# Cross-attention and a mixture of experts on Trainium2: the experts' results are added into the output tensor itself

## The chip, the cores and the metric

The kernel runs on one core of one Trainium2 chip, written against the engines directly: TensorE (PE) for matrix products, VectorE (DVE), ScalarE (ACT), GpSimd (POOL), and SyncE (SP), which here only issues DMA transfers. All engines run at the same time and meet at semaphores. The metric is device time of the program in microseconds; what the host does with inputs and outputs is not in it.

## The reference

```python
x = x + xattn(layernorm(x), ctx)        # x: 2 x 1024 x 256, ctx: 2 x 77 x 256, 16 heads of 16
x = x + ffn(layernorm(x))
# ffn, for each of the 2048 tokens:
gate_scores = softmax(xf @ gate_w)                      # 8 experts
topk_scores, topk_idx = top_k(gate_scores, 2)           # and scaled to sum to 1
h = gelu(einsum('td,edf->etf', xf, w1) + b1)            # 256 -> 1024
y = einsum('etf,efd->etd', h, w2) + b2                  # 1024 -> 256
out = topk_scores[0] * y[topk_idx[0]] + topk_scores[1] * y[topk_idx[1]]
```

Everything is float32. The kernel computes only the two chosen experts of each token.

## The kernel before, in words

The 2,048 tokens are 16 tiles of 128 rows, worked in 8 pairs. A first stage computes attention pair by pair, and for each pair three things: x1, the input with attention added; xn2, its normalised rows, which the experts read; and the routes, the two experts of each token.

Two scratch tensors in device memory take these rows, each with 2,048 + 128 rows of 256 numbers: `xn2_rows` (the trace calls it `xn_rows`) and `acc_rows`. SP's `rows_store` writes x1 of a pair into `acc_rows` (L245) and xn2 into `xn2_rows` (L249). The 128 spare rows at the end of each are written once, early (L229, L230).

A route is a row of `slot_table`: the token's number and its weight, sorted by expert into blocks of 128. Blocks that are not full are padded with rows whose token numbers name the spare rows and whose weight is 0. There are 39 blocks. The first six are written out by hand, among the work of the last pairs; then comes a loop (`Fori`), and the last ones are written out again.

For each block n the engines do this:

- SP loads the block's table (L259), and the 1 MB of first-layer weights of the expert of block n + 3 (L255).
- POOL gathers the block's 128 rows of `xn2_rows` by an indirect DMA (L370, into `xg`).
- TensorE turns them (L691), multiplies by the first layer (L707) and by the second (L721). ScalarE applies the activation between the two (L502). VectorE copies the turned rows (L1218).
- VectorE adds the second bias (L1226, `yb`), waits until the add of block n - 1 has landed (semaphore `added`), copies the block's token numbers (L1230, `sidx`), scales the rows by their weights (L1232, `ys`), and signals by a small memset (L1234, `gs`).
- POOL adds the 128 rows into `acc_rows` by an indirect DMA that accumulates (L377). It raises `added` by 16 when it has landed. This serial order lets two adds never touch one row at once.

When all 39 adds have landed, SP copies the 2,048 rows of `acc_rows` to the output, one DMA of 2 MB (L291), and waits for it (`out_stored`). The program ends there; the waits at its end carry line L68.

Each engine has its own queue of instructions in program order. The order is written out by hand.

Of the kernel before, what the change touches and what calls it, by code (L numbers as in the profile page):

```python
# [5 lines left out]
F32 = mybir.dt.float32  # L6
# [6 lines left out]
P = 128  # L13
BATCH, SEQ, D = 2, 1024, 256
# [8 lines left out]
TOKENS = BATCH * SEQ  # L23
TILES = TOKENS // P
PAIRS = TILES // 2
# [8 lines left out]
ROWS = TOKENS + P  # L34
LN_EPS, HEAD_EPS = 1e-5, 1e-6

EARLY_PAIRS = 4
# [20 lines left out]

def xattn_moe_kernel(nc, x, ctx_in, wqT, q_b, wkvT, kv_b, qn_w, qn_b, kn_w, kn_b, woT, out_b,
                     gate_w, w1, b1, w2, b2, c_ident, c_masks, c_upper, c_cos, c_sin,  # L60
                     c_slots, c_tokens, c_expert, c_block, out):
    x_v = x.rearrange("b (t p) d -> p (b t) d", p=P)
    out_rows = out.rearrange("b s d -> (b s) d")
    slot_table = nc.dram_tensor("slot_table", (SLOTS, 2), I32).ap()
    xn2_rows = nc.dram_tensor("xn2_rows", (ROWS, D), F32).ap()
    acc_rows = nc.dram_tensor("acc_rows", (ROWS, D), F32).ap()

    with ExitStack() as ctx:  # L68
        def sb(name, shape, dt=F32):
            return ctx.enter_context(nc.sbuf_tensor(name, shape, dt))  # L70

        def sem(name):
            return ctx.enter_context(nc.semaphore(name))
# [40 lines left out]
        xall = sb("xall", [P, TILES, D])  # L114
# [10 lines left out]
        on, oTs = sb("on", [P, 2, D]), sb("oTs", [P, 2, KD, P])  # L125
# [23 lines left out]
        gidx, sidx = sb("gidx", [P, 1], I32), sb("sidx", [P, 1], I32)  # L149
        hTs = sb("hTs", [P, W1_RING, KF, P])  # L150
        xg, xgTs = sb("xg", [P, D]), sb("xgTs", [P, KD, P])
        yb, ys = sb("yb", [P, D]), sb("ys", [P, D])
# [4 lines left out]
            front_steps output_steps tail_steps route_steps xn_ready xT_done xnTs_ready q_done qc_ready  # L157
            qsq_done qr_ready qT_done qTs_ready pT_done pTs_ready
            pv_done o_ready oT_done oTs_ready a_done x1_ready xn2_ready xn2_stored
            acc_stored xn2_late acc_late late_filled xn2T_done xn2Ts_ready logits_done lsub_ready gexp_done mask_ready rank_done  # L160
            slots_ready pos_ready x_next padded scattered  meta_steps list_steps meta_ready
            table_in idx_ready gathered xgT_done xgTs_ready hT_done
            gelu_done y_done yb_ready block_steps y_ready added out_stored""".split()
        s = {n: sem(n) for n in names}
        w1_in = [sem(f"w1_in{n}") for n in range(W1_RING)]
        s_done, low_ready, exp_done = ([sem(f"{n}{third}") for third in range(len(THIRDS))]
# [12 lines left out]
        def settled(eng):  # L179


            eng.sem_inc(s["paced"], 1)
# [9 lines left out]
        def _(sp):  # L192
# [34 lines left out]
            sp.dma_start(slot_table, c_slots).then_inc(s["padded"], 16)  # L227
            sp.wait_ge(s["prep"], 1)
            sp.dma_start(xn2_rows[TOKENS:ROWS, :], on[:, 0, :]).then_inc(s["xn2_stored"], 16)  # L229
            sp.dma_start(acc_rows[TOKENS:ROWS, :], on[:, 0, :]).then_inc(s["acc_stored"], 16)  # L230
            sp.dma_start(b1s[:], b1.rearrange("e (j p) -> p (e j)", p=P),
                         allow_slow_non_contiguous=True).then_inc(s["b1_in"], 16)
            for e in range(EXPERTS):
# [6 lines left out]
            def rows_store(t):  # L240
                kept = "stored" if t < EARLY_PAIRS else "late"
                if t == EARLY_PAIRS:
                    sp.wait_ge(s["late_filled"], 16)
                sp.wait_ge(s["x1_ready"], t + 1)
                sp.dma_start(  # L245
                    acc_rows[0:TOKENS, :].rearrange("(t p) d -> p t d", p=P)[:, 2 * t:2 * t + 2, :],
                    xall[:, 2 * t:2 * t + 2, :]).then_inc(s["acc_" + kept], 16)
                sp.wait_ge(s["xn2_ready"], 2 * t + 2)
                sp.dma_start(  # L249
                    xn2_rows[0:TOKENS, :].rearrange("(t p) d -> p t d", p=P)[:, 2 * t:2 * t + 2, :],  # L250
                    xn2[:]).then_inc(s["xn2_" + kept], 16)
# [19 lines left out]
            for t in range(EARLY_PAIRS + 1):  # L271
                rows_store(t)
# [4 lines left out]
            for n in range(W1_RING):  # L277
                table_load(n)
            rows_store(PAIRS - 3)
            rows_store(PAIRS - 2)  # L280
            next_loads(0, 0)
            rows_store(PAIRS - 1)
# [4 lines left out]
            with sp.Fori(UNROLLED // W1_RING, BLOCKS // W1_RING - 1) as m:  # L287
                for place in range(W1_RING):
                    next_loads(W1_RING * m + place, place)
            sp.wait_ge(s["added"], 16 * BLOCKS)  # L290
            sp.dma_start(out_rows.rearrange("(a r) d -> a (r d)", a=P),  # L291
                         acc_rows[0:TOKENS, :].rearrange("(a r) d -> a (r d)", a=P)
                         ).then_inc(s["out_stored"], 16)
            sp.wait_ge(s["out_stored"], 16)

        @block.gpsimd
        def _(pool):
# [66 lines left out]
            def gather(n):  # L364
                pool.wait_ge(s["table_in"], 16 * n + 16)
                settled(pool)
                nc.gpsimd.tensor_copy(gidx[:], table[:, bass.ds(n, 1), 0]).then_inc(s["idx_ready"], 1)  # L367
                pool.wait_ge(s["idx_ready"], n + 1)
                settled(pool)
                nc.gpsimd.indirect_dma_start(  # L370
                    xg[:], None, xn2_rows, bass.IndirectOffsetOnAxis(ap=gidx[:, 0:1], axis=0)
                ).then_inc(s["gathered"], 16)

            def add_back(n):

                settled(pool)
                nc.gpsimd.indirect_dma_start(  # L377
                    acc_rows, bass.IndirectOffsetOnAxis(ap=sidx[:, 0:1], axis=0), ys[:], None,
                    compute_op=ALU.add).then_inc(s["added"], 16)

            def turn_of_rows(n):
# [3 lines left out]
            def back(n):  # L385
                pool.wait_ge(s["y_ready"], n + 1)
                add_back(n)

            pool.wait_ge(s["xn2_stored"], 16 + 16 * EARLY_PAIRS)
            pool.wait_ge(s["acc_stored"], 16 + 16 * EARLY_PAIRS)  # L390
            gather(0)
            turn_of_rows(1)
            root_of_x1(PAIRS - 1)
# [15 lines left out]
            scatter(PAIRS - 1, 1)  # L409
            back(5)  # L410
            pool.wait_ge(s["xn2_late"], 16 * (PAIRS - EARLY_PAIRS))
            pool.wait_ge(s["acc_late"], 16 * (PAIRS - EARLY_PAIRS))
            with pool.Fori(UNROLLED, BLOCKS - 3) as n:
                turn_of_rows(n + 3)
                back(n)
# [363 lines left out]
        def _(dve):  # L779
# [146 lines left out]
            def output(t, j):  # L926
                if t == 0:
                    dve.wait_ge(s["xn2_stored"], 16)
                    dve.wait_ge(s["acc_stored"], 16)
                else:  # L930
                    dve.wait_ge(s["oT_done"], t)
                o3 = o_bank[:, 0:HEADS * (HD + 1)].rearrange("p (h d) -> p h d", d=HD + 1)
                dve.wait_ge(s["pv_done"], 4 * t + 2 * j + 2)
                co(v.reciprocal(rden[:, j, :].unsqueeze(2), o3[:, :, HD:HD + 1]))
                co.sync()
                v.tensor_tensor(on[:, j, :].rearrange("p (h d) -> p h d", d=HD), o3[:, :, 0:HD],
                                rden[:, j, :].unsqueeze(2).to_broadcast([P, HEADS, HD]), ALU.mult
                                ).then_inc(s["o_ready"], 1)
# [123 lines left out]
            def step(i):  # L1062
# [23 lines left out]
                at(route, i - 2, 10)  # L1086
                at(route, i - 2, 8)
                at(output, i, 0)
                if i == EARLY_PAIRS + 2:
                    block_list(0, EARLY, False)  # L1090
# [21 lines left out]
                if i == -2:  # L1112
                    key_part(3)
                at(output, i, 1)
                at(newton, i + 2, 3)
                if i == -2:
# [203 lines left out]
```

## Time and profile before

| | us |
|---|---|
| median of 3 runs (lowest, highest) | 523.03 (521.29, 524.63) |
| the profiled execution, its own time | 524.59 |
| its span, first to last instruction | 522.7 |
| TensorE busy | 442.6 (85%) |
| VectorE busy | 218.2 (42%) |
| ScalarE busy | 201.1 (38%) |
| POOL busy | 168.1 (32%) |
| mean granted clock of TensorE, share of full speed | 0.951 |

Busy time counts instructions in execution; engines overlap, so the shares don't add to 100. DMA issues do not count as busy on the engine that issues them, except the indirect ones of POOL, whose rows are built by that engine. The share of an engine is a mean over stages, so it does not say what ends last in any one of them. In a row of the trace, `out<-in` are the names of the tiles written and read, `<-` in brackets is what an engine waited for, and a row of windows gives the busy time of each engine between two points.

### The profile page before, as it was taken

The page shows a single profiled execution, that of the slowest core. Times are in us where ns is not written, and L with a number is a line of the kernel's source. Part 1 is how long each engine was busy: PE and PEld are TensorE (multiplying, and loading weights), DVE is VectorE, ACT ScalarE, POOL GpSimd, SP SyncE. Part 2 cuts the span into 40 slices and gives each one's busy share as a digit, 9 for nine tenths or more (in the row PEclk, how much of TensorE's full clock was granted, in tenths as well). Part 3 has the DMA queues.
Part 4 walks back from the last instruction along what each step waited for, and adds up shares of the span by engine and source line. Part 5 has one row for each costly group of instructions (what it writes and reads, how often), then busy time and mean ns, then how long its engine had stood idle before and what let it go on. Part 6 is the DMA issues. An engine that isn't in the chain of part 4 may idle for free.

```text
span 522.7 us, 10537 instructions
## 1 busy us (share of the span) xinstructions
PE 442.6 (85%) x2928; PEld 396.5 (76%) x2929; DVE 218.2 (42%) x803; ACT 201.1 (38%) x691; POOL 168.1 (32%) x187
## 2 busy tenths in 40 slices
PE   4247999999999708886986999999999999999970
PEld 1135888878887607884985999999999999999960
DVE  5878889999998502321411112121121211212110
ACT  1107766776776403532131333223332233322310
POOL 2410011342433131351432443334434344333321
PEclk9859999999999958997998999999999999999996
DMA  6608991302203734466436666665666765667215
GB/s 164 174 8 155 355 351 42 41 22 21 42 23 106 137 71 142 137 117 160 115 20 192 200 191 195 196 200 160 159 190 194 201 163 158 189 192 195 37 20 171
DMA packets 58074, 73.27 MB, mean 140 GB/s; under 512 B 25350, under 2 KB 46240, under 8 KB 57856
## 3 DMA queue, kind: packets, MB, share of 16 engines
q1 hardware_dynamic: 49536, 62.69, 41.3%
q0 software_dynamic: 8512, 10.26, 12.1%
q8 instruction: 13, 0.21, 0.2%
q14 instruction: 13, 0.11, 0.1%
HBM read 63.16 MB, written 12.90 MB: 146 GB/s over the span
## 4 chain that ended last, share of the span: by engine, by line
PE 53%; DVE 22%; DMA 10%; issue 7%; POOL 3%; SPq 1%; POOLq 0%; DVEq 0%
PE bank L721 24%; PE bank L707 23%; DMA xg<-xn_rows,gidx 5%; DMA slot_table<-entry,slots 3%; DVE low L922 3%; PE bank L691 2%; PE bank L590 1%; DVE xn L811 1%; DMA sinw<-in 1%; PE bank L576 1%; DVE bst L800 1%; DVE qc L845 1%; POOL slot_table L316 1%; DVE qr L849 1%; DVE qr L869 1%
## 5 line engine op out<-in xcount | busy, mean ns | idle before, releaser
L502 ACT ACTIVATE hTs<-bank,b1s 128x128 f32<-128x128 f32 x312 | 88.6, 370 | 186.7 <-PE bank L707 178.4
L707 PEld LDWEIGHTS bank<-xgTs,w1b 128*128 128x128 f32 x1248 | 146.6, 194 | 5.4 <-issue 3.5
L707 PE MATMUL bank<-xgTs,w1b 128*128 128x128 f32 x1248 | 147.4, 277 | 3.0 <-issue 3.0
L721 PE MATMUL bank<-w2s,hTs 128*128 x624 | 145.3, 387 | 1.8 <-ACT hTs L502 0.9
L721 PEld LDWEIGHTS bank<-w2s,hTs 128*128 128x128 f32 x624 | 118.1, 194 | 18.1 <-issue 2.9
L377 POOL DMA_INDIRECT acc_rows<-ys,sidx x39 | 61.9, 1588 | 122.9 <-DVE gs L1234 115.4
L1226 DVE TENSOR_TENSOR yb<-bank,b2s 128x256 f32<-128x256 f32 x39 | 16.6, 425 | 130.2 <-PE bank L721 130.2
L447 ACT ACTIVATE probs<-bank,low 128x77 f32<-128x77 f32 x256 | 59.8, 348 | 3.4 <-DVE low L922 3.0
L1218 DVE COPY xgTs<-bank 128x256 f32<-128x256 f32 x39 | 16.5, 424 | 101.6 <-PE bank L691 101.5
L370 POOL DMA_INDIRECT xg<-xn_rows,gidx x39 | 39.4, 1010 | 32.7 <-POOL gidx L367 31.2
L316 POOL DMA_INDIRECT slot_table<-entry,slots x32 | 32.0, 1000 | 39.8 <-DVE slots L1060 29.0
L552 PE MATMUL bank<-kz,qTs 128*128 128x308 f32 (+2 forms) x128 | 41.4, 435 | 2.2 <-ACT probs L447 2.2
L301 POOL TENSOR_TENSOR bst<-bst,power 128x2 f32<-128x2 f32 x16 | 11.3, 708 | 98.7 <-DVE bst L805 94.9
L576 PE MATMUL bank<-vpack,pTs 128*128 128x136 f32 (+1 forms) x320 | 42.1, 281 | 1.0 <-ACT pTs L456 0.9
L576 PEld LDWEIGHTS bank<-vpack,pTs 128*128 128x128 f32 (+1 forms) x320 | 39.6, 190 | 2.7 <-ACT pTs L456 1.5
L691 PE MATMUL bank<-ident,xg 128*128 128x128 f32 x78 | 15.7, 285 | 23.1 <-DMA xg<-xn_rows,gidx 23.1
L922 DVE TENSOR_REDUCE low<-bank 128x6 f32<-128x462 f32 (+1 forms) x48 | 27.7, 577 | 4.0 <-PE bank L552 4.0
L691 PEld LDWEIGHTS bank<-ident,xg 128*128 128x128 f32 x78 | 9.8, 146 | 24.3 <-DMA xg<-xn_rows,gidx 13.1
L456 ACT COPY pTs<-bank 128x384 f32<-128x384 f32 x64 | 24.5, 446 | 3.6 <-PE bank L564 3.5
L552 PEld LDWEIGHTS bank<-kz,qTs 128*128 128x128 f32 x128 | 19.9, 194 | 4.5 <-ACT probs L447 3.1
L564 PE MATMUL bank<-ident,probs 128*128 128x128 f32 (+1 forms) x160 | 22.8, 273 | 0.4 <-issue 0.4
L564 PEld LDWEIGHTS bank<-ident,probs 128*128 128x128 f32 (+1 forms) x160 | 18.2, 139 | 4.0 <-issue 4.0
(138 smaller groups left out, 363.9 us busy)
## 6 DMA issues: line engine op xcount, KB each, us to landing
w1b<-in SPq DMA_DIRECT2D x39, 1024.0 KB
w2s<-in SPq DMA_DIRECT2D x8, 1024.0 KB, 12.2
acc_rows<-xall SPq DMA_DIRECT2D x8, 256.0 KB
xn_rows<-xn SPq DMA_DIRECT2D x8, 256.0 KB, 9.2
xall<-in SPq DMA_DIRECT2D x1, 1536.0 KB, 8.6
b2s<-in SPq DMA_DIRECT2D x1, 1024.0 KB, 11.3
table<-slot_table SPq DMA_DIRECT2D x39, 1.0 KB
xg<-xn_rows,gidx POOLq DMA_INDIRECT x39
```

Of the source, the lines that this page charges most:

```text
L316: nc.gpsimd.indirect_dma_start(slot_table, bass.IndirectOffsetOnAxis(ap=slots[:, j, k:k + 1], axis=0), entry[:, j, k, :], None).then_inc(s ...
L370: nc.gpsimd.indirect_dma_start(xg[:], None, xn2_rows, bass.IndirectOffsetOnAxis(ap=gidx[:, 0:1], axis=0)).then_inc(s["gathered"], 16)
L377: nc.gpsimd.indirect_dma_start(acc_rows, bass.IndirectOffsetOnAxis(ap=sidx[:, 0:1], axis=0), ys[:], None, compute_op=ALU.add).then_inc(s[" ...
L447: last = nc.scalar.activation(probs[:, j, h // HPC, h % HPC * KEYS:(h % HPC + 1) * KEYS], score_banks[third][:, (h - lo) * KEYS:(h - lo + ...
L502: last = nc.scalar.activation(hTs[:, place, j, :], hT_banks[a][:, (j % 4) * P:(j % 4 + 1) * P], ACT.Gelu, bias=b1s[:, bass.ds(KF * e + j, 1)])
L552: last = mm(score_banks[third][:, at:at + (hi - lo) * KEYS], qTs[:, lo // HPC, j * P:(j + 1) * P], kz[p // PAIRS_B][:, lo:hi, :].rearrange ...
L564: done = nc.tensor.transpose(turn_banks[part][0:hi - lo, (n - first) * P:(n - first + 1) * P], probs[:, j, c, lo:hi], ident[:])
L576: last = mm(o_bank[:, group * c:group * (c + 1)], pTs[0:hi - lo, c, n, :], vpack[b][0:hi - lo, c, n, :], start=n == 0, stop=n == len(PACKS ...
L691: last = nc.tensor.transpose(xg_bank[:, k * P:(k + 1) * P], xg[:, k * P:(k + 1) * P], ident[:])
L707: last = mm(hT_banks[j // 4][:, (j % 4) * P:(j % 4 + 1) * P], w1b[:, place, k, j * P:(j + 1) * P], xgTs[:, k, :], start=k == 0, stop=k == ...
L721: last = mm(y_bank[:, 0:D], hTs[:, place, j, :], w2s[:, bass.ds(KF * e + j, 1), :].rearrange("p a d -> p (a d)"), start=j == 0, stop=j == ...
L922: v.tensor_reduce(low[:, j, lo:hi], score_banks[third][:, 0:(hi - lo) * KEYS].rearrange("p (h n) -> p h n", n=KEYS), AX.X, ALU.min).then_i ...
```

## The change

The output tensor is made 2,176 rows long, the size `acc_rows` had, and takes its place: x1 is stored there, its last 128 rows are the spare ones, and the experts' results are added there. `acc_rows`, the copy at the end and its wait are gone. SP's last wait is now the one for all adds. The host takes the first 2,048 rows of what comes back.

```diff
@@ xattn_moe_kernel
-                     c_slots, c_tokens, c_expert, c_block, out):
+                     c_slots, c_tokens, c_expert, c_block, out_rows):
     x_v = x.rearrange("b (t p) d -> p (b t) d", p=P)
-    out_rows = out.rearrange("b s d -> (b s) d")
     slot_table = nc.dram_tensor("slot_table", (SLOTS, 2), I32).ap()
     xn2_rows = nc.dram_tensor("xn2_rows", (ROWS, D), F32).ap()
-    acc_rows = nc.dram_tensor("acc_rows", (ROWS, D), F32).ap()
...
-            sp.dma_start(acc_rows[TOKENS:ROWS, :], on[:, 0, :]).then_inc(s["acc_stored"], 16)
+            sp.dma_start(out_rows[TOKENS:ROWS, :], on[:, 0, :]).then_inc(s["rows_stored"], 16)
...
                 sp.dma_start(
-                    acc_rows[0:TOKENS, :].rearrange("(t p) d -> p t d", p=P)[:, 2 * t:2 * t + 2, :],
-                    xall[:, 2 * t:2 * t + 2, :]).then_inc(s["acc_" + kept], 16)
+                    out_rows[0:TOKENS, :].rearrange("(t p) d -> p t d", p=P)[:, 2 * t:2 * t + 2, :],
+                    xall[:, 2 * t:2 * t + 2, :]).then_inc(s["rows_" + kept], 16)
...
             sp.wait_ge(s["added"], 16 * BLOCKS)
-            sp.dma_start(out_rows.rearrange("(a r) d -> a (r d)", a=P),
-                         acc_rows[0:TOKENS, :].rearrange("(a r) d -> a (r d)", a=P)
-                         ).then_inc(s["out_stored"], 16)
-            sp.wait_ge(s["out_stored"], 16)
...
                 nc.gpsimd.indirect_dma_start(
-                    acc_rows, bass.IndirectOffsetOnAxis(ap=sidx[:, 0:1], axis=0), ys[:], None,
+                    out_rows, bass.IndirectOffsetOnAxis(ap=sidx[:, 0:1], axis=0), ys[:], None,
                     compute_op=ALU.add).then_inc(s["added"], 16)
...
@@ kernel
-    args.append(nc.dram_tensor("out_0", (BATCH, SEQ, D), F32, kind="ExternalOutput").ap())
+    args.append(nc.dram_tensor("out_0", (ROWS, D), F32, kind="ExternalOutput").ap())
...
-    return done.results[0]["out_0"]
+    return done.results[0]["out_0"][0:TOKENS].reshape(BATCH, SEQ, D)
```

The other changed lines rename the semaphores `acc_stored` and `acc_late` to `rows_stored` and `rows_late` where they are waited for. The only queue whose instructions change is SP's, at its end. There the last rows before are these (L254 to L255 load the last weights, L287 closes the loop, L68 is the end of the program):

```order
L254 TENSOR_LOAD meta
L254 ISA x2
L255 ISA
L255 DMA w1b<-in 128x2x1024
L287 REGISTER_ALU
L287 COMPARE_AND_BRANCH
L291 DMA out<-acc_rows 32x16384 [waits added]
L68 UNCONDITIONAL_BRANCH [waits out_stored]
```

and with the change, two lines further up in the file:

```order
L252 TENSOR_LOAD meta
L252 ISA x2
L253 ISA
L253 DMA w1b<-in 128x2x1024
L285 REGISTER_ALU
L285 COMPARE_AND_BRANCH
L66 UNCONDITIONAL_BRANCH [waits added]
```

The wait for `added` has moved from the copy to the end of the program, and the wait for `out_stored` is gone.

## Rows read from the trace of the kernel before

**Rows 1.** Windows of core 0: us, busy by engine, clock, DMA share, GB/s

```profile
core 0: us, PE busy (x) PEld busy (x) DVE busy (x) ACT busy (x) POOL busy (x), PEclk, DMA share, GB/s
275.00:499.00 224.00, 219.39 (x1501) 206.08 (x1500) 39.79 (x150) 68.47 (x240) 84.14 (x90) 0.99 0.63 176
499.00:508.90 9.90, 7.81 (x38) 6.28 (x36) 1.35 (x6) 1.27 (x5) 2.17 (x2) 1.00 0.23 26
508.90:514.00 5.10, 0.00 (x0) 0.00 (x0) 0.42 (x3) 0.00 (x0) 1.55 (x1) 0.89 0.24 26
514.00:516.00 2.00, 0.00 (x0) 0.00 (x0) 0.00 (x0) 0.00 (x0) 0.00 (x0) 0.50 1.13 393
516.00:518.00 2.00, 0.00 (x0) 0.00 (x0) 0.00 (x0) 0.00 (x0) 0.00 (x0) 0.50 0.33 131
518.00:520.00 2.00, 0.00 (x0) 0.00 (x0) 0.00 (x0) 0.00 (x0) 0.00 (x0) 0.50 1.38 524
520.00:522.70 2.70, 0.00 (x0) 0.00 (x0) 0.00 (x0) 0.00 (x0) 0.00 (x0) 0.50 0.00 0
```

**Rows 2.** Chain that ended last, from the page: shares of the span by engine

```profile
PE 53%; DVE 22%; DMA 10%; issue 7%; POOL 3%; SPq 1%; POOLq 0%; DVEq 0%
```

**Rows 3.** Chain in order of time, 500:523 (start us, us, what)

```profile
499.85 3.25 PE bank L721 x15
...
504.95 3.87 DMA acc_rows<-ys,sidx
...
509.94 1.77 POOLq L68
```

**Rows 4.** Timeline at the end (start us, us, engine line op, idle before, releaser)

```profile
508.84 0.15 DVE L1230 COPY sidx<-table 128x1 int32<-128x1 int32 x1 [0.75 <-DMA acc_rows<-ys,sidx]
...
509.32 0.06 DVE L1234 MEMSET gs<- 128x2 f32 x1
510.16 1.55 POOL L377 DMA_INDIRECT acc_rows<-ys,sidx  x1 [3.66 <-DVE gs L1234]
513.99 0.55 SPq L291 DMA_DIRECT2D out<-acc_rows  x1
```

**Rows 5.** Waits of SP's queue (us in total, times, longest us)

```profile
SPq L291 <- DMA acc_rows<-ys,sidx: 34.6, 1, 34.6
...
SPq L68 <- DMA out<-acc_rows: 7.8, 1, 7.8
...
SPq L68 <- PEq L68: 0.2, 1, 0.2
```

**Rows 6.** DMA issues, all of the run (KB each, median us to landing)

```profile
w1b<-in SPq DMA_DIRECT2D x39, 1024.0 KB
...
acc_rows<-xall SPq DMA_DIRECT2D x8, 256.0 KB
...
acc_rows<-ys,sidx POOLq DMA_INDIRECT x39, 3.9
...
out<-acc_rows SPq DMA_DIRECT2D x1, 8.3
```

**Rows 7.** Line L377 (the adds), 300:500: count, ns min/median/max; landing us

```profile
L377 POOL DMA_INDIRECT acc_rows<-ys,sidx x28: 1575/1588/1590, 302.2 to 498.1; - x28
...
DMA to landing us min/median/max: 3.6/3.8/4.8
```

**Rows 8.** Waits of TensorE (us in total, times, longest us)

```profile
PE bank L691 <- DMA xg<-xn_rows,gidx: 23.1, 5, 10.9
```

**Rows 9.** Line L377, the whole run, the same columns

```profile
L377 POOL DMA_INDIRECT acc_rows<-ys,sidx x39: 1547/1589/1632, 216.6 to 510.2; - x39
...
DMA to landing us min/median/max: 3.6/3.9/10.5
```

**Rows 10.** Bytes of the run, from the page

```profile
HBM read 63.16 MB, written 12.90 MB: 146 GB/s over the span
```

**Rows 11.** Timeline of one round of the loop, 488 to 498.5

```profile
490.81 1.59 POOL L377 DMA_INDIRECT acc_rows<-ys,sidx  x1 [3.08 <-DVE gs L1234]
...
492.64 0.42 DVE L1218 COPY xgTs<-bank 128x256 f32<-128x256 f32 x1 [2.63 <-PE bank L691]
...
496.55 0.14 DVE L1230 COPY sidx<-table 128x1 int32 x1
...
497.20 0.06 DVE L1234 MEMSET gs<- 128x2 f32 x1
...
498.05 1.57 POOL L377 DMA_INDIRECT acc_rows<-ys,sidx  x1 [5.65 <-DVE gs L1234]
```

More of the change, by code:

```diff
@@ L159, in xattn_moe_kernel @@
             pv_done o_ready oT_done oTs_ready a_done x1_ready xn2_ready xn2_stored
-            acc_stored xn2_late acc_late late_filled xn2T_done xn2Ts_ready logits_done lsub_ready gexp_done mask_ready rank_done
+            rows_stored xn2_late rows_late late_filled xn2T_done xn2Ts_ready logits_done lsub_ready gexp_done mask_ready rank_done
             slots_ready pos_ready x_next padded scattered  meta_steps list_steps meta_ready
             table_in idx_ready gathered xgT_done xgTs_ready hT_done
-            gelu_done y_done yb_ready block_steps y_ready added out_stored""".split()
+            gelu_done y_done yb_ready block_steps y_ready added""".split()
         s = {n: sem(n) for n in names}
@@ L389, in _ @@
             pool.wait_ge(s["xn2_stored"], 16 + 16 * EARLY_PAIRS)
-            pool.wait_ge(s["acc_stored"], 16 + 16 * EARLY_PAIRS)
+            pool.wait_ge(s["rows_stored"], 16 + 16 * EARLY_PAIRS)
             gather(0)
@@ L411, in _ @@
             pool.wait_ge(s["xn2_late"], 16 * (PAIRS - EARLY_PAIRS))
-            pool.wait_ge(s["acc_late"], 16 * (PAIRS - EARLY_PAIRS))
+            pool.wait_ge(s["rows_late"], 16 * (PAIRS - EARLY_PAIRS))
             with pool.Fori(UNROLLED, BLOCKS - 3) as n:
@@ L928, in output @@
                     dve.wait_ge(s["xn2_stored"], 16)
-                    dve.wait_ge(s["acc_stored"], 16)
+                    dve.wait_ge(s["rows_stored"], 16)
                 else:
```

## The prediction, made before the changed kernel was run

> **What bounds the kernel now.** I read the windows, the chain, the end of the timeline, the waits of SP's queue, the DMA issues, then one round of the expert loop.
>
> The windows show two kinds of stretch. From 275 to 499 us TensorE is busy 219.39 of 224 us: the expert loop is bound by it. From 508.9 on it does nothing, and from 514 on no engine does [rows 1]. So 8.7 us of the span (522.7 - 514.0) are DMA alone. What moves there is 2 x 393 + 2 x 131 + 2 x 524 GB/s x us = 2.10 MB, which is the 2,048 rows of 1 KB of the result, and then 2.7 us in which no byte moves.
>
> The chain of waits is no help with this, and a reader should see why: its shares add to 96% [rows 2], its last piece is POOL's line L68, which ends at 509.94 + 1.77 = 511.71 us [rows 3], and the last 11 us are in no piece of it. The timeline has them. The last add is issued at 510.16, and SP issues the copy at 513.99 [rows 4]. SP had stood there for 34.6 us until the last add had landed; behind the copy it waits 7.8 us more, for the copy [rows 5]. From issue to landing the copy took 8.3 us [rows 6], so it landed at 522.29, and 522.7 - 522.3 = 0.4 us are left for the end of the program, in which SP waits 0.2 us for TensorE's queue [rows 5].
>
> **The change part by part.**
>
> *The copy and its wait go.* The queue of SP now ends with the wait for the 39th add, which it had already. That wait ended at about 513.97 us: the last add's issue, 510.16, and its landing 3.8 later [rows 4, 7]. Nothing lies beside the copy, so all of it is on the path: from 513.99 to 522.29, **8.3 us**. The 0.4 us behind it stay. New span: 513.97 + 0.4 = 514.4 us. What is late next is the last add, and behind it nothing: POOL's own last piece ended at 511.71.
>
> The row has 8.3 us for 2.10 MB read and written. The Trainium skill (DMA: Bandwidth & Descriptors, Anatomy of one DMA) fits a DMA of GpSimd's path as 2.0 us and the bytes over 436 GB/s, which for 2.10 MB is an estimate of 6.8 us; by that the gain would be 6.9 and the time 516.1. The row is of this very copy, so it decides.
>
> *The rows ahead of the experts go to another tensor.* Eight stores of 256 KB [rows 6] and one of 128 KB are issued at the same places of SP's queue with the same shapes and semaphores; only the tensor differs. None of them is waited for late: TensorE's waits of the middle are for gathered rows of the other tensor, 23.1 us in 5 [rows 8]. Cost 0. If the new place in memory crowded the queue otherwise, the cover is that table of five waits, and I price it as a rival.
>
> *The adds go to another tensor.* 39 of them [rows 9]; the same 128 rows of 1 KB, the same indices, the same spare rows for the padding. No row shows an add into the output tensor, so I bound it. Below: 3.6 us to land, the quickest in the loop, against 3.8 [rows 7]. Only the last two are exposed (the add issued at 504.95 was waited for until 508.84, then the last [rows 4]), so a gain of 2 x 0.2 = 0.4 us at most. Above: 4.8, the slowest of the 28 in the loop [rows 7], 2 x 1.0 = 2.0 us of loss. I take 3.8, the median of the nearest rows, cost 0. What speaks for it: the output lies in the same device memory. Written bytes are 12.90 MB [rows 10]; 39 adds of 131,072 bytes are 5.11, two sets of 2,048 rows 4.19, the half set filled early 1.05, the slot table and its entries 0.19, two sets of spare rows 0.26, together 10.80, and only with the copy's 2.10 does the sum come to 12.90.
>
> *The rest.* The first tensor (2.2 MB), its name and one semaphore go, and the output grows by 128 rows, which the host cuts off outside the measured time: 0. The order on TensorE, VectorE, ScalarE and POOL is the same row for row.
>
> **Sum.** The profiled execution took 524.59 us, 1.89 above its span. 524.59 - 8.3 = 516.3. It stands 1.56 above the median of the runs shown, 523.03; nothing of the 8.3 us depends on that, so against the median the forecast is 523.03 - 8.3 = **514.7 us**.
>
> **The rivals.**
>
> *A. Adds into the output land later, and the loop turns into a chain of adds (slower).* In a round of the loop an add is issued at 490.81 and the next at 498.05, a period of 7.24 us that TensorE sets [rows 11]. VectorE may write the next indices only when the last add has landed; at the end of the program that path is bare: the add of 504.95 landed at 504.95 + 3.87 = 508.82, the next was issued at 510.16, 1.34 us with the wake-up [rows 3, 4]. The ring is landing + 1.34, and overtakes 7.24 where an add needs 5.9 us. Up to there only the two exposed adds pay, 2 x 2.1 = 4.2. Past it each of the last 30 adds pays in full: 8.3 = 4.2 + 30 x, x = 0.14. So from 6.04 us per add, 2.2 above today's, the kernel is slower than before. At 6.5 us it is 2 x 2.7 + 28 x 0.6 = 22.2 above the forecast, 536.9 us. For it: one add of the run took 10.5 us [rows 9], and between 275 and 499 us the DMA engines are busy 0.63 of the time [rows 1]. Against: that 10.5 falls outside the loop, where 28 adds stay within 4.8, and the copy wrote its 2.10 MB into that very tensor in the 6 us from 514 to 520, 350 GB/s [rows 1]. Chance 0.05.
>
> *B. The middle is re-timed by the new addresses.* Five gathers are waited for by TensorE, the longest 10.9 us [rows 8]; they go through the DMA engines that also carry the 39 loads of 1 MB [rows 6]. One such wait more gives 514.7 + 10.9 = 525.6, one fewer 503.8. For it: the waits exist and nothing in the order fixes their length. Against: three runs of the same program lie within 3.3 us, and the stores keep place and size. Chance 0.10, half of it to each side.
>
> *C. The gain does not show.* The end of the program may have to wait for something that the copy covers today, for instance the DMA queue of POOL coming to rest: then part or all of 8.3 us comes back, up to 523.0. For it: the chain ends in POOL's L68 and says nothing of what follows [rows 3]. Against: L68 was over at 511.71, and nothing but SP's 7.8 us wait stands behind it [rows 5]. Chance 0.05.
>
> **How the numbers follow.** The forecast has 0.80, A 0.05, B 0.10, C 0.05. Its own range: the runs shown reach from 521.29 to 524.63, less 8.3 is 513.0 to 516.3; the bounds of the adds carry it to 513.0 - 0.4 = 512.6 below and 514.7 + 2.0 = 516.7 above. For 8 in 10 I go 1 us further on each side for the small cases of B and C: **511.6 to 517.7**. About 1%, 5.2 us, is what a measurement here tells from no change, so faster means below 517.8. Faster: the forecast and half of B, 0.85. Same: C 0.05, the later half of B 0.04, the mild end of A 0.02, together 0.11. Slower: the rest of A 0.03 and of B 0.01, 0.04.
>
> **What would show it.** Right, step by step: the span ends 0.4 us behind the landing of the last add, at about 514.4; no copy into the output among the DMA issues; bytes read and written both 2.10 MB lower, 61.07 and 10.80; adds landing in 3.6 to 4.8 us in the loop, median 3.8; TensorE busy nearly throughout the loop, with a period of 7.24 us between adds. Wrong: adds near 6 us and a TensorE that waits in the loop for VectorE's rows (A); a sum of waits for gathered rows far from 23.1 us (B); a wait of several us behind the last landing (C).

## The result: 518.9 us, less than half of the gain that was forecast

| | median us | runs | range |
|---|---|---|---|
| before | 522.30 | 8 | 520.24 to 524.63 |
| with the change | 518.91 | 8 | 517.07 to 520.59 |

The ratio is 0.9929, 95% interval 0.9903 to 0.9956: a real gain of 3.4 us between the medians, or 3.7 by the ratio, where 8.3 were forecast. The time lies above the stated range of 511.6 to 517.7, and also above the 517.8 below which the prediction would have called it faster: it falls in "same", which had a chance of 0.11. Here and below, ratios leave out an execution more than 1.5% above the fastest of its kernel; only one was, among those without the copy. The profiled execution took 518.02 us with a span of 516.2.

The bytes are as they should be, and so are the adds. First the page's line on bytes, then the DMA issues (KB each, median us from issue to landing), then the line of the adds in the loop, 300 to 500 us:

```profile
HBM read 61.07 MB, written 10.80 MB: 139 GB/s over the span
```

```profile
out<-xall SPq DMA_DIRECT2D x8, 256.0 KB, 3.5
...
out<-ys,sidx POOLq DMA_INDIRECT x39, 3.8
```

```profile
L371 POOL DMA_INDIRECT out<-ys,sidx x28: 1574/1588/1590, 300.4 to 495.4; - x28
...
DMA to landing us min/median/max: 3.7/3.8/5.1
```

Against [rows 6, 7, 10] this is 2.10 MB less read and written, no copy, and adds that land as quickly as before. The windows of the changed kernel show where time still goes at the end (busy us of each engine, clock, DMA share, GB/s):

```profile
core 0: us, PE busy (x) PEld busy (x) DVE busy (x) ACT busy (x) POOL busy (x), PEclk, DMA share, GB/s
275.00:496.30 221.30, 218.79 (x1496) 205.83 (x1497) 39.84 (x150) 67.29 (x236) 82.02 (x89) 0.99 0.63 176
...
505.90:510.90 5.00, 0.00 (x0) 0.00 (x0) 0.47 (x3) 0.00 (x0) 1.55 (x1) 0.92 0.26 26
510.90:516.20 5.30, 0.00 (x0) 0.00 (x0) 0.00 (x0) 0.00 (x0) 0.00 (x0) 0.50 0.00 0
```

The last 5.3 us are empty: no engine busy, no byte moved. Before, the stretch with no engine busy was 8.7 us long, most of it a copy [rows 1]. SP's waits name the gap, in the form of [rows 5]:

```profile
SPq L66 <- DMA out<-ys,sidx: 34.5, 1, 34.5
...
SPq L66 <- PEq L66: 4.9, 1, 4.9
```

SP sees the last add land, and then waits 4.9 us where it waited 0.2 before. The engine named, TensorE's queue, had long been done. The view of one source line lists what every queue does at the program's end (duration ns min/median/max, first and last start):

```profile
L66 POOLq EVENT_SEMAPHORE  x2: 17/17/17, 516.0 to 516.1; - x2
L66 ACTq DRAIN  x1: 682/682/682, 497.6 to 497.6; - x1
L66 PEldq DRAIN  x1: 2777/2777/2777, 502.1 to 502.1; - x1
...
L66 DVEq DRAIN  x1: 17/17/17, 506.7 to 506.7; - x1
L66 POOLq DRAIN  x1: 8951/8951/8951, 507.0 to 507.0; - x1
...
L66 SPq DRAIN  x1: 13/13/13, 511.3 to 511.3; - x1
L66 SPq EVENT_SEMAPHORE  x1: 17/17/17, 516.1 to 516.1; - x1
```

Each engine's queue ends with an instruction named DRAIN, and behind it all meet by semaphore events. POOL's drain begins as the last add is issued and takes 8.95 us: 507.03 + 8.95 = 515.98. POOL's own events follow it, then SP's at 516.1, and the span ends at 516.2. The same view of the kernel before, which the prediction did not use, has the same drain:

```profile
L68 POOLq DRAIN  x1: 8951/8951/8951, 509.9 to 509.9; - x1
L68 SPq COMPARE_BRANCH  x1: 38/38/38, 522.4 to 522.4; - x1
```

It ended at 509.94 + 8.95 = 518.9, 3.4 us ahead of the copy's landing at 522.3. The copy hid it. With the 0.2 us from the drain's end to the span's end in the changed kernel, taking the copy away leaves 519.1 of 522.7: it could gain 3.6 us and no more.

For a gap, the Trainium skill (Perfetto Trace Analysis, Optimization Strategy) advises to find the semaphore that is waited on and the instruction that will update it. Here POOL's semaphore events at 516.0 to 516.1, right behind its drain, come just before SP's at 516.1; the row of waits names TensorE's queue instead.

### The profile page after: what moved, and what is told of

Read it like the earlier page. It is cut to its first block, busy times and chain, and to the rows that moved or that the text cites. A ratio compares the mean times of both kernels' runs of the same rounds, so it can differ in the third digit from the quotient of the medians.

```text
span 516.2 us, 10536 instructions
## 1 busy us (share of the span) xinstructions
PE 443.7 (86%) x2928; PEld 396.7 (77%) x2929; DVE 218.9 (42%) x803; ACT 201.2 (39%) x691; POOL 168.0 (33%) x187
## 3 DMA queue, kind: packets, MB, share of 16 engines
q0 software_dynamic: 8512, 10.26, 12.4%
## 4 chain that ended last, share of the span: by engine, by line
PE 56%; DVE 23%; DMA 9%; issue 7%; POOL 1%; SPq 1%; POOLq 0%; DVEq 0%; ACT 0%
PE bank L715 25%; PE bank L701 24%; DMA xg<-xn_rows,gidx 4%; DVE low L916 3%; DMA slot_table<-entry,slots 3%; PE bank L685 2%; PE bank L584 1%; DVE xn L805 1%; PE bank L570 1%; PE bank L536 1%; DVE bst L794 1%; DVE qc L839 1%; DVE qr L843 1%; DMA w1b<-in 1%; DVE qr L863 1%
## 5 line engine op out<-in xcount | busy, mean ns | idle before, releaser
L371 POOL DMA_INDIRECT out<-ys,sidx x39 | 61.9, 1587 | 122.9 <-DVE gs L1228 115.4
L295 POOL TENSOR_TENSOR bst<-bst,power 128x2 f32<-128x2 f32 x16 | 11.3, 707 | 100.1 <-DVE bst L799 88.6
L685 PE MATMUL bank<-ident,xg 128*128 128x128 f32 x78 | 15.7, 284 | 20.8 <-DMA xg<-xn_rows,gidx 20.8
```

The source lines that it names most:

```text
L371: nc.gpsimd.indirect_dma_start(out_rows, bass.IndirectOffsetOnAxis(ap=sidx[:, 0:1], axis=0), ys[:], None, compute_op=ALU.add).then_inc(s[" ...
L685: last = nc.tensor.transpose(xg_bank[:, k * P:(k + 1) * P], xg[:, k * P:(k + 1) * P], ident[:])
```

## The experiments

Theory D: POOL's drain behind its last add sets the end, whatever tensor is added to. Theory T: the missing gain is spent on the new tensor or in the middle of the program. The first four runs shared one chip, where before had a median of 522.0 us.

**The drain taken away, in the changed kernel.**

```diff
-        block = ctx.enter_context(nc.Block())
+        block = ctx.enter_context(nc.Block(no_gpsimd_drain=True))
```

> The changed kernel, with the end of the program told to meet on semaphores alone, so that POOL does not drain its DMA queue; SP still waits for the landing of all 39 adds. Theory D (POOL's drain of 8.95 us behind its last add now sets the end, and the copy hid it): SP's wait of 4.9 us at the end goes, 518.9 - 4.7 = 514.2 us, within 1 us. Theory T (the missing part of the gain is spent on the new target tensor or in the middle of the program): nothing changes, 518.9 us.

Measured: 514.44 us, ratio 0.9828 (0.9789 to 0.9867). A second series on another chip gave 514.94 us against 523.51, ratio 0.9823 (0.9785 to 0.9861):

> The changed kernel without a drain of POOL at the end, again, beside the other two on the same chip: 514.4 us, 0.983 of before.

SP's waits of the first:

```profile
SPq L66 <- DMA out<-ys,sidx: 34.6, 1, 34.6
...
SPq L66 <- PEq L66: 0.2, 1, 0.2
```

The 4.9 us are 0.2 again, and 4.5 us of time (518.96 - 514.44, the changed kernel on the same chip below) are gone with them. This version beats both kernels: 1.7% below before, against 0.7% for the change by itself. SP still waits in it for the landing of all 39 adds.

**The same edit in the kernel before.**

> The kernel before, with the same edit: no drain of POOL at the end, the copy stays. Theory D: the drain ended at 518.9 us of the span, 3.5 us ahead of the copy's landing, so nothing changes: within 0.5 us of before. A rival in which the drain slows the copy or the end in any other way: faster by 1 us or more.

Measured: 521.94 us, ratio 0.9995 (0.9967 to 1.0022). The drain cost nothing there that the interval shows, as D says: two removals, of which either alone gains little or nothing, and both together 1.7%.

**The copy taken away, the adds left in the scratch tensor, the output left unwritten.**

```diff
             sp.wait_ge(s["added"], 16 * BLOCKS)
-            sp.dma_start(out_rows.rearrange("(a r) d -> a (r d)", a=P),
-                         acc_rows[0:TOKENS, :].rearrange("(a r) d -> a (r d)", a=P)
-                         ).then_inc(s["out_stored"], 16)
-            sp.wait_ge(s["out_stored"], 16)
```

> The kernel before without the copy and its wait, so the adds still go to the scratch tensor and the output is left unwritten. Theory D: same as the changed kernel, 3.4 to 3.7 us below before, 518.7 us, whatever tensor the adds go to. Theory T: the full price of the copy shows, 8.3 us below before, 514.0 us.

Measured: 517.88 us without the one execution of 526.01 (518.52 with it), ratio 0.9912 (0.988 to 0.9945), 4.1 us below before where theory T had 8.3. The drain reads as in the changed kernel:

```profile
L68 POOLq DRAIN  x1: 8951/8951/8951, 509.5 to 509.5; - x1
```

The old tensor gives the time of the new one within the intervals (below), and the same tail. Theory T has fallen.

**The changed kernel beside them.**

> The changed kernel again, beside the others on the same chip. Both theories: 518.9 us, 0.993 of before.

Measured: 518.96 us, ratio 0.9942 (0.991 to 0.9973).

The executions differ by some us before the tail is reached, so the sharpest reading is from the issue of the last add (its row in the timeline) to the end of the span. The row of the changed kernel, then that of the changed kernel without the drain:

```profile
507.25 1.55 POOL L371 DMA_INDIRECT out<-ys,sidx  x1 [3.39 <-DVE gs L1228]
```

```profile
509.01 1.55 POOL L371 DMA_INDIRECT out<-ys,sidx  x1 [3.57 <-DVE gs L1228]
```

| kernel | last add issued | span | tail |
|---|---|---|---|
| before | 510.16 | 522.7 | 12.6 |
| before, no drain | 507.85 | 520.2 | 12.4 |
| changed | 507.25 | 516.2 | 8.95 |
| changed, again | 512.98 | 521.9 | 8.95 |
| no copy, scratch tensor | 509.68 | 518.6 | 8.95 |
| changed, no drain | 509.01 | 513.3 | 4.3 |
| changed, no drain, again | 511.84 | 516.1 | 4.2 |

Copy without drain, 12.4; drain without copy, 8.95; neither, 4.2 to 4.3, which is a landing of 3.8 and 0.4 to 0.5 for the meeting. The copy's full price is 12.6 - 4.3 = 8.3 us, as forecast (12.4 - 4.3 = 8.1 between the two kernels without the drain); with the drain in place 3.6 of it can be had.

**What sets the length of the drain.** Two runs changed when it starts, and what was drained before it. On this chip before had a median of 526.27 us, so times are read against it.

```diff
             for n in range(BLOCKS - 3, BLOCKS):
                 back(n)
+            pool.wait_ge(s["added"], 16 * BLOCKS)
```

> The changed kernel, with POOL told to wait for the landing of its last add before it reaches the end of the program and its drain. Theory F (the drain is a fixed piece of work of 8.95 us on POOL, whatever is in flight): it starts 3.8 us later, when the add has landed, and ends 3.8 us later: 518.9 + 3.8 = 522.7 us; if the 1.8 us in which the add itself is still being issued are part of the 8.95, it is 7.2 long and the time 521.0. Theory Q (the drain waits for the queue to come to rest, a fixed time after the last landing): the end stays where it is, 518.9 us, and the drain is shorter by the 3.8 us that POOL waited.

Measured: 525.03 us, ratio 0.9969 (0.9923 to 1.0015); the changed kernel has 0.9929 to 0.9942 in the other series, so by the medians the wait lost some 1.5 to 2 us, but its interval reaches down to those values. The length of the drain decides:

```profile
L66 POOLq DRAIN  x1: 7173/7173/7173, 517.1 to 517.1; - x1
```

Theory Q has fallen: with every DMA of POOL landed the drain still takes 7.17 us, the 8.95 less the 1.77 us from its start to the end of the last add's issue. So it is no wait for one of these landings. The last add was issued at 513.25 and the span ends at 524.5, a tail of 11.3 us instead of 8.95: 2.3 more, near the 2.1 of F's 521.0 and not the 3.8 of its 522.7.

```diff
             for n in range(BLOCKS - 3, BLOCKS):
+                if n == BLOCKS - 1:
+                    nc.gpsimd.drain()
                 back(n)
```

> The changed kernel, with one more drain of POOL ahead of the last add. Theory F (each drain is a fixed 8.95 us): the last add is issued only when the first drain is over, 502.1 + 8.95 = 511.1 instead of 507.3, and the second drain takes 8.95 again: 518.9 + 3.9 = 522.8 us. Theory G (a drain pays for what POOL has issued since the last one, here 110 indirect DMAs): the first takes about 8.95, the second little, and the landing of the last add sets the end: 511.2 + 3.6 + 0.4 against the 516.2 of the span now, 518.9 - 1.0 = 517.9 us.

Measured: 522.75 us, ratio 0.9931 (0.9891 to 0.997). F's 522.8 against 522.3 before would be 1.001, outside of it; G's 517.9, or 0.992, is inside, as is the changed kernel's own 0.993. The first drain is at L412, the second at the end:

```profile
L412 POOLq DRAIN  x1: 8873/8873/8873, 506.2 to 506.2; - x1
```

```profile
L66 POOLq DRAIN  x1: 4037/4037/4037, 515.7 to 515.7; - x1
```

The first held the last add back until 515.91, 9.5 us behind the one before it, as both theories said; the second took 4.04 us and ended at 519.7, where the last add, issued at 515.9, landed 3.8 us later. F has fallen: a second drain is short. This makes the drain something that can be hidden without leaving it out:

```diff
+            nc.gpsimd.drain()
             for n in range(BLOCKS - 3, BLOCKS):
                 back(n)
```

> The changed kernel, with one more drain of POOL ahead of the last three adds, where POOL has nothing to issue for 5.6 us. Theory G (a drain works through what POOL has issued since the last one; 107 indirect DMAs here, about 7.2 us): it makes the first of the three adds some 1.5 us late, which the next wait of 5.3 us takes up, and the drain at the end has three DMAs left and is over when the last add has landed: as without a drain at the end, 514.4 us. Rival H (the first drain of a program pays a fixed price, later ones only the landing of what is in flight): the same time here, 514.4. Theory F (a fixed price for each): no gain against the changed kernel, 518.9 us.

Measured: 515.92 us, ratio 0.984 (0.9798 to 0.9882), beside 514.94 without a drain, and the two intervals overlap. POOL's adds there (start us, us, then the idle time before each):

```profile
492.70 1.59 POOL L371 DMA_INDIRECT out<-ys,sidx  x1 [3.11 <-DVE gs L1229]
502.05 1.57 POOL L371 DMA_INDIRECT out<-ys,sidx  x1 [7.76 <-issue]
507.04 1.55 POOL L371 DMA_INDIRECT out<-ys,sidx  x1 [3.41 <-DVE gs L1229]
512.09 1.55 POOL L371 DMA_INDIRECT out<-ys,sidx  x1 [3.50 <-DVE gs L1229]
```

The add behind the drain is 9.35 us after the one ahead of it, 2.1 more than the 7.24 of the loop, and the next two follow at 5.0, the bare ring of landing and issue. From the first of these adds to the last are 19.39 us, against 19.19 (492.65 to 511.84) in the run without a drain: a cost of 0.2 us. Its tail is 516.2 - 512.1 = 4.1 us. The hidden drain gains as much as leaving it out, as far as these runs can tell.

> As the last one, and POOL waits for the landing of its last add before the end, so that the drain at the end has nothing in flight and its length is its own work for three DMAs. Theory G: 7.17 us for 110 is 0.065 us each, so 0.2 us. A fixed part of the drain would show as more. The time 514.4 + 0.2 to 514.4 + 1.

A single time, 517.44 us, above the 514.6 to 515.4 expected, but not to be told from the run without the wait (513.13 to 518.07). What is read here is the drain, with three DMAs behind the earlier one and nothing in flight:

```profile
L66 POOLq DRAIN  x1: 301/301/301, 515.1 to 515.1; - x1
```

0.30 us, where 0.2 was expected of G without a fixed part. A last run set G against H:

> The changed kernel, with two more drains of POOL: one ahead of the loop, behind 47 indirect DMAs (32 scatters of routes, 9 gathers, 6 adds), and one ahead of the last three adds, behind 60 more. Read are the lengths of the drains, not the time. With nothing in flight a drain of 110 took 7.17 us and one of 3 took 0.30, 0.064 us each and 0.11 fixed; a drain behind an add that is still being issued shows some 1.8 us more. Theory G (a drain works through what was issued since the last one): the first 1.8 + 0.1 + 47 x 0.064 = 4.9 us or the landing of what is in flight, if that is later; the second 1.8 + 0.1 + 60 x 0.064 = 5.7; the third about 4, the landing of the last add. Rival H (only the first drain of a program is dear): the first 8.9, the second and third about 4, the landing of an add.

The second and the third of its drains:

```profile
L411 POOLq DRAIN  x1: 6637/6637/6637, 492.8 to 492.8; - x1
```

```profile
L66 POOLq DRAIN  x1: 4049/4049/4049, 511.9 to 511.9; - x1
```

H expected about 4 us for both; the second of the program takes 6.64, so not only the first is dear. It ended at 499.4, 2.5 us behind the landing of the add that was in flight (issued at 492.91, landed 4.0 later), so it isn't a wait for that landing either. But G's 5.7 is missed by 0.9 too, and the first drain took 10.75 us, with scatters and an add in flight among the loads of weights; its own work can't be told from their landing.

The run with the hidden drain has one at the same place, where it is the first of its program and has 107 DMAs behind it:

```profile
L410 POOLq DRAIN  x1: 8618/8618/8618, 492.6 to 492.6; - x1
```

The run with the wait took 8.98 us there. So the same place costs 2.0 to 2.3 us more behind 107 DMAs than behind 60; whether that is for the 47 DMAs or for being the first, these runs can't tell. What stands is that a drain behind more of POOL's work took longer: 0.30 us behind 3 DMAs, 4.9 behind 60 (6.64 less the 1.7 to the end of the last add's issue), 7.17 behind 110. Whether it goes by DMAs, by their rows (32 of the 110 are scatters of 8 bytes a row, the 60 are all rows of 1 KB) or by the time since the last drain, which grew along with them, stays open.

## Why the prediction was wrong, step by step

- *The copy is on the path, 8.3 us from issue to landing.* Right in size: 12.6 - 4.3 us between the tails with both and with neither.
- *"What is late next is the last add, and behind it nothing: POOL's own last piece ended at 511.71."* This step failed. POOL's last piece in the chain, L68 with 1.77 us [rows 3], was the head of an instruction of 8.95 us; the chain shows it only up to 509.94 + 1.77, where the add's own issue ended. The text saw that the last 11 us were in no piece, and yet took the end of the last piece for the end of the work. Late next was the drain, at 518.9 of the span. 522.3 + 0.4 was the end before; 518.9 + 0.2 is what the change could leave: 3.6 us, and 3.4 to 3.7 were measured.
- *The 0.4 us behind the last wait stay.* Wrong by 4.7, for the same reason: from the last add's landing (507.25 + 3.8 = 511.05) to the end of the span are some 5.1 us. They are right where no drain is left, 4.3 - 3.8 = 0.5.
- *The Trainium skill's fit of the copy, 6.9 us of gain and 516.1.* The fit gives 6.8 us, so the gain should read 6.8 and the time 516.2. The copy took 8.3 (12.6 - 4.3), so the row was the better price; that 516.2 lies nearer to the result is luck, for it misses the drain as well.
- *Stores and adds into the other tensor cost 0.* Right, as far as the intervals tell: the scratch tensor without the copy gives 517.9, the output tensor 519.0, and both have a tail of 8.95; landing 3.8 at the median, though one add of the loop took 5.1, above the bound of 4.8.
- *Rival A, a chain of adds.* Did not come. Adds stay 7.2 us apart in the loop (issued at 488.18 and 495.41), and the landing of 3.8 us is far from the 5.9 at which the loop would have turned. Its price counts 30 adds of the loop in one sum and 28 in the next; by 30 it would be 23.4 us instead of 22.2.
- *Rival B, a re-timed middle.* TensorE's waits for gathered rows are 20.8 us in 5 against 23.1 [rows 8]; within what the other executions show (19.5 to 23.5), and no part of the missing gain.
- *Rival C, the end of the program waits for POOL's queue.* This is what came, with 4.7 of the 8.3 us back. It was given 0.05. The argument against it was the misread end of L68, so the chance was as wrong as the step. The words of the rival, that the chain "says nothing of what follows", were the reason to ask each queue what it does on the last line.

The prediction's list of signs had it: "a wait of several us behind the last landing (C)" is the row of 4.9 us.

## What to carry to other kernels

Before you take away the last thing on the path, list what every queue does on the program's last line, drains included, and take the latest end among them as the new end; a chain that stops short of the span's end has not told you what comes last. A gain at the tail is the distance to the next latest, not the price of what was removed. Where POOL issues many indirect DMAs, drain it while it is idle and the last rounds still compute, or, if another engine already waits for all landings, end the program without its drain.

## What the runs showed of the hardware

A drain of POOL is not a wait for its DMAs alone. With all of them landed it took 7.17 us behind 110 indirect DMAs and 0.30 us behind 3. With one in flight and little behind it, it ended with the landing (4.04 us, 515.7 to 519.7). The drains of SP and VectorE in the changed kernel took 13 and 17 ns. ScalarE's took 682 ns and ended at 498.3, where its last activation ended; TensorE's took 2,777 ns and ended at 504.9, where its last matmuls ended.

The Trainium skill (VectorE: DVE Perf Modes, The DRAIN you can't avoid) has the drains that the runtime puts before and behind a kernel at about 12 ns, constant, on all five engines. The drains here are the kernel's own, as an argument of its block takes POOL's away. SP's 13 and VectorE's 17 ns are near that figure; ScalarE's, TensorE's and POOL's are not, so for a kernel's own drains the measurement decides.
